# Scaling all rows of W1 and W3 on ScalarE in the preparation of an adaLN block

## The diff under test

ScalarE scales all four row tiles of each group. GpSimd's function for its three tiles goes, with its calls and its semaphore, and TensorE waits for ScalarE's signal alone.

```diff
-ACT_SCALED = 1
...
             def prep_w13(g):
                 pe.wait_ge(w13_scaled, g + 1)
-                pe.wait_ge(w13_scaled_too, g + 1)
...
             def scale_w13(g):
 
                 act.wait_ge(w13_pow2, g + 1)
-                for k in range(ACT_SCALED):
+                for k in range(G):
                     n = g * G + k
                     ins = act.activation(stage[g % 4][:, k], stage[g % 4][:, k], ACT.Copy, scale=s13[:, n:n + 1])
                 ins.then_inc(w13_scaled, 1)
...
-            def scale_w13(g):
-
-                pool.wait_ge(w13_pow2, g + 1)
-                for k in range(ACT_SCALED, G):
-                    n = g * G + k
-                    rows = stage[g % 4][:, k]
-                    ins = pool.tensor_tensor(rows, rows, s13[:, n:n + 1].to_broadcast([P, D]), ALU.mult)
-                ins.then_inc(w13_scaled_too, 1)
...
-            scale_w13(0)
             for j in range(J):
-                for g in w13_of(j):
-                    if g + 1 < 2 * GROUPS:
-                        scale_w13(g + 1)
```

More of the change, by code:

```diff
@@ L186, in adaln_block @@
         scales, win_hi, wout_hi, win_split = map(sem, ("scales", "win_hi", "wout_hi", "win_split"))
-        w13_norms, w13_pow2, w13_scaled, w13_scaled_too, w13_turned, w13_hi, w13_lo = map(sem, (
-            "w13_norms", "w13_pow2", "w13_scaled", "w13_scaled_too", "w13_turned", "w13_hi", "w13_lo"))
+        w13_norms, w13_pow2, w13_scaled, w13_turned, w13_hi, w13_lo = map(sem, (
+            "w13_norms", "w13_pow2", "w13_scaled", "w13_turned", "w13_hi", "w13_lo"))
         w2_tail_in = [sem("w2_chunk2_in"), sem("w2_chunk3_in")]
```

## The computation

```python
def _L0_ffn_ref(x, W1, W2, W3):
    up_gate = jnp.einsum('bsd,hd->bsh', x, W1)
    up_lin = jnp.einsum('bsd,hd->bsh', x, W3)
    hidden = jax.nn.silu(up_gate) * up_lin
    hidden = fwht(hidden)
    out = jnp.einsum('bsh,dh->bsd', hidden, W2)
    return out
...
h = _layernorm(x, axis=-1) * (1 + ca) + sa
x = x + ga * _L0_attn_ref(h, L0_attn_W_in, L0_attn_b_in, L0_attn_W_out, L0_attn_b_out, L0_attn_gamma, L0_attn_beta)
h = _layernorm(x, axis=-1) * (1 + cb) + sb
x = x + gb * _L0_ffn_ref(h, L0_ffn_W1, L0_ffn_W2, L0_ffn_W3)
return x
```

## Baseline

| what | before |
|---|---|
| time, median of 3 runs | 2896.56 us (2895.29 to 2896.61) |
| profiled execution, its own time | 2894.41 us |
| span of the profiled execution | 2892.6 us |
| busy PE | 2765.3 us, 96% |
| busy DVE | 1745.4 us, 60% |
| busy ACT | 741.0 us, 26% |
| busy POOL | 539.6 us, 19% |

### Its profile

How to read it: one execution, slowest core, us unless ns; L and a number is a source line. 1 busy time by engine, 2 the same in 40 slices (tenths; PEclk the granted TensorE clock), 3 DMA queues, 4 the chain that set the end, 5 groups by cost and what they waited for, 6 DMA issues and landing times.

```text
span 2892.6 us, 38503 instructions
## 1 busy us (share of the span) xinstructions
PE 2765.3 (96%) x12748; PEld 1268.8 (44%) x12748; DVE 1745.4 (60%) x4408; ACT 741.0 (26%) x1270; POOL 539.6 (19%) x566
## 2 busy tenths in 40 slices
PE   5556999999999999999999999999999999999999
PEld 2323444444444444444444444444444444444444
DVE  5988657474755747475674747466574747657521
ACT  4532222222222222222122222222222222222211
POOL 1362212111121212112121211112121111212111
PEclk9778999999999999999999999999999999999999
DMA  7302012030302113030211203031110303011010
GB/s 248 124 24 75 16 56 56 23 89 5 92 15 67 44 27 84 9 102 1 85 27 51 61 12 99 1 92 20 55 56 22 89 5 92 15 58 52 23 41 15
DMA packets 190988, 153.67 MB, mean 53 GB/s; under 512 B 141360, under 2 KB 142640, under 8 KB 188192
## 3 DMA queue, kind: packets, MB, share of 16 engines
q1 hardware_dynamic: 190752, 150.61, 18.1%
HBM read 83.27 MB, written 33.75 MB: 40 GB/s over the span
## 4 chain that ended last, share of the span: by engine, by line
PE 91%; DVE 5%; issue 2%; DMA 0%; POOL 0%; SPq 0%; ACT 0%; POOLq 0%; DVEq 0%; ACTq 0%
PE lin_ps L439 8%; PE lin_ps L440 8%; PE lin_ps L441 8%; PE gate_ps L439 8%; PE acc L462 8%; PE acc L463 8%; PE acc L464 8%; PE gate_ps L440 8%; PE gate_ps L441 8%; PE bank L439 7%; PE bank L440 7%; PE bank L441 7%; DVE w L651 1%; PE bank L478 0%; DVE rs_t L701 0%
## 5 line engine op out<-in xcount | busy, mean ns | idle before, releaser
L1174 POOL TENSOR_TENSOR hl<-hid,hl 128x512 f16<-128x512 f32 x256 | 309.5, 1209 | 1813.1 <-ACT hl L1052 1813.1
L911 DVE SCALAR_TENSOR_TENSOR hid<-lin_ps,u,hid 128x512 f32<-128x512 f32 x256 | 192.1, 751 | 511.5 <-PE lin_ps L441 466.9
L439 PE MATMUL gate_ps<-h2t,w 128*128 128x512 f16 x1024 | 388.8, 380 | 12.4 <-DVE h2t L904 12.4
L440 PE MATMUL gate_ps<-h2t,w 128*128 128x512 f16 x1024 | 388.8, 380 | 0.0
L441 PE MATMUL gate_ps<-h2t,w 128*128 128x512 f16 x1024 | 388.8, 380 | 0.0
L439 PE MATMUL lin_ps<-h2t,w 128*128 128x512 f16 x1024 | 388.1, 379 | 0.3 <-DVE hid L911 0.3
L462 PE MATMUL acc<-w2t,hl 128*128 128x512 f16 x1024 | 388.1, 379 | 0.1
L440 PE MATMUL lin_ps<-h2t,w 128*128 128x512 f16 x1024 | 388.1, 379 | 0.0
L441 PE MATMUL lin_ps<-h2t,w 128*128 128x512 f16 x1024 | 388.1, 379 | 0.0
L463 PE MATMUL acc<-w2t,hl 128*128 128x512 f16 x1024 | 388.1, 379 | 0.0
L464 PE MATMUL acc<-w2t,hl 128*128 128x512 f16 x1024 | 388.1, 379 | 0.0
(11 more groups left out here) (213 smaller groups left out, 3645.3 us busy)
## 6 DMA issues: line engine op xcount, KB each, us to landing
xa<-in_L_attn_X SPq DMA_DIRECT2D x16, 1024.0 KB, 5.5
x_rows<-xa SPq DMA_DIRECT2D x64, 256.0 KB, 2.1
xb<-x_rows SPq DMA_DIRECT2D x16, 1024.0 KB, 4.8
block_out<-xb SPq DMA_DIRECT2D x64, 256.0 KB, 2.1
w2t<-in_L_ffn_W SPq DMA_DIRECT2D x8, 1024.0 KB, 6.1
ca<-mod_rows SPq DMA_DIRECT2D x32, 256.0 KB, 5.0
sa<-mod_rows SPq DMA_DIRECT2D x32, 256.0 KB, 5.2
w<-in_L_wmod SPq DMA_DIRECT2D x6, 1024.0 KB, 13.8
```

What stands on the lines that cost most here:

```text
L439: pe.matmul(ps, lh, rh, start=k == 0, stop=False)
L440: pe.matmul(ps, lh, rl, start=False, stop=False)
L911: dve.scalar_tensor_tensor(hid[:], lin_ps[:], u3[:, j:j + 1], hid[:], ALU.mult, ALU.mult).then_inc(hid_done, 1)
L1174: pool.tensor_tensor(hl[:, j % 2, 1], hid[:], hl[:, j % 2, 0], ALU.subtract).then_inc(lo_done, 1)
```

## Measured

New time over old: 0.9972, so close to no change.

| what | before | after |
|---|---|---|
| time, median of 9 runs each | 2895.46 us | 2886.47 us |
| range | 2894.02 to 2896.61 us | 2885.72 to 2889.22 us |
| profiled execution: its own span | 2892.6 us | 2884.0 us |

The ratio of the two is 0.9972, with a 95% interval of 0.9963 to 0.9981: the changed kernel is faster. The medians lie 9.0 us apart, the spans of the two profiled executions 8.6 us; the interval reaches from 5.5 to 10.7 us.

The account below looks back on a forecast made before the run. The prediction took VectorE's chain to bound the preparation, handing over to a steady part where TensorE is busy nearly all the time. Gains of 8.9 + 2.9 = 11.8 us, less 1.3 us, gave 2886.0 us, range 2882.0 to 2892.0.

Parts of the forecast that it names:

- VectorE bounds the preparation: From about 57 to 110 us VectorE runs without a gap, so its gain or loss there moves the kernel's time.
- The stalls beside groups 0 to 4: VectorE's operations on SBUF stretch beside GpSimd's scalings up to 110 us; removing these excesses gains 8.9 us.
- the step that failed: Slots of groups 5, 6 and 7: the 0.7 us stall removed and the new wait for high halves cancel, net 0.
- In slot 7, where GpSimd's last scaling went: After 152.35 us GpSimd's W2 transform steps start 3.1 us earlier, and VectorE's small steps come free about 2.9 us earlier.
- The 1.3 us taken off: Deduction from the summed gain for modulation vector loads and waits on ScalarE that a faster VectorE meets: 1.3 us.
- The way to a slower kernel that was named: Stretched operations not GpSimd's doing: only ScalarE's 1.9 us in three slots remains, +5.6 us, 2902 us; slower by over 0.2%: 0.05.

## Review

### Why the prediction was right, and the step of it that failed

The main cause: GpSimd's scalings of W1 and W3 stalled VectorE, which sets the pace of the preparation (the first 265 us, in which the weights are scaled, turned and split), and without them VectorE gets through the first five of the eight groups of row tiles 8.9 us sooner. The last three groups bring nothing net. With GpSimd put back to the same scalings on a tile that nobody reads, and all scaling that counts on ScalarE, the kernel took 2897.74 us, against 2895.04 us before the change and 2886.47 us with it: the gain does not come from an earlier end of the scaling, but from GpSimd standing still.

- VectorE bounds the preparation, and what it gains there moves the end of the kernel. This held: it started the steady part, all that follows the preparation, 9.08 us sooner, and the span of the profiled execution shrank by 8.6 us.
- The stalls beside groups 0 to 4 were put at 8.9 us by taking each stretched operation's time less that of the same operation alone. Measured: 3.09 + 2.06 + 1.67 + 2.41 = 9.23 us. The difference lies in groups 0 and 1, where the same sum over the trace of before gives 3.09 us and the prediction counted 2.8. With the change made for these five groups alone the kernel took 2887.54 us, 0.9971 of the time before, against 0.9972 for the whole change.
- "In the slots of groups 5, 6 and 7 ... the stall that goes (0.7 us) and the new wait about cancel, net 0." The slots are the stretches of the preparation into which attention work is laid between the groups; each scales the group after its own. This is the step that failed. The stall went (0.75 us) and the wait for the high halves of the weights, which ScalarE copies, came (0.76 us idle, 0.85 us against the work of before), as foreseen. But ScalarE's three further scalings push back all that stands behind them in its queue, and there the squared norms of the group after next, from which VectorE makes that group's scales, come right behind the high halves; VectorE wants them as soon as it has subtracted. That second wait, 1.34 us in slot 5 and 1.41 us in slot 6, was not seen, and the two slots cost 3.0 us where nothing was forecast. With the change for groups 5, 6 and 7 alone the kernel took 2895.62 us against 2895.04 us, no gain; with the whole change and these norms moved to earlier idle time of ScalarE, the two waits for norms were gone and it took 2884.14 us.
- In slot 7, where GpSimd's last scaling went, its steps of W2's transform start sooner and stall VectorE for a shorter time; 2.9 us were forecast and 2.38 us measured. GpSimd's additions did end 3.0 us sooner against VectorE's work (at 154.96 us, 9.83 us ahead of before, where VectorE came into the slot 6.84 us ahead); but at that moment VectorE had three small steps more to go than before, 0.6 us.
- The 1.3 us taken off for the loads of the modulation vectors and for waits on ScalarE: the changed kernel shows no wait for those loads (one of 0.44 us shows where groups 0 to 4 alone were changed), and 0.32 us for norms of group 3, so ScalarE's idle time up to group 4 was not quite enough. About 1.0 us of the allowance stood unused against the 3.0 us of the step that failed.
- That 2886.0 us were forecast and 2886.47 us measured is in part luck. The forecast gain was 10.5 us; the medians lie 9.0 us apart, and the terms measured above add up to 8.1 us (9.23 - 0.32 - 3.04 + 2.38, less 0.14 at the start of the steady part). The forecast was taken from 2896.56 us, the median of three runs of the kernel before; nine runs have a median of 2895.46 us, from which the same sum gives 2885.0 us. Of the profiled lead 0.97 us is, besides, only how the first loads fell.
- The way to a slower kernel that was named, stretched operations that are not GpSimd's doing (2902 us), did not come about: they went when its scalings went and came back with them.

The Trainium skill states, in "SBUF — State Buffer", section "Who interferes with whom": "A DVE instruction with two SBUF inputs contends with a GpSimd instruction that reads SBUF". The traces agree: the modulations, with both tensors in SBUF, go from 3.08 to 1.41 us, while the subtraction with one input in PSUM takes 2.47 us beside a scaling of GpSimd (at 117.11 us, before) and 2.48 us without one. Two inputs are not needed for a stall here: a step of the reciprocal root that reads one tensor of 128x4 took 0.97 us beside a scaling and takes 0.17 us without.

### What to carry to other kernels

Where GpSimd works beside a VectorE that sets the pace, price a GpSimd instruction by what VectorE's operations on SBUF lose beside it, not by who waits for its output: compare one operation's length in slots with GpSimd's work and without. When work goes to another engine, read on in that engine's queue: what stands behind the added work, and who wants that next, not only the signal that the work itself gives. And a change made for a part of the groups shows which of them pay: here five of eight bring all of the gain, and the other three nothing.

### What the runs showed of the hardware

In these traces the stall follows the length of GpSimd's instruction and not the size of VectorE's. Beside scalings of about 1.0 us each a step on 128x4 lost 0.80 us, and each of the two modulations of 128x512 lost 0.84 us on average. One and the same product of 128x128 (the last step of the rotation) took 0.29 us with GpSimd idle, 1.04 us where GpSimd began a row of scalings of about 1.0 us each, and 2.35 us where it began a row of additions of W2's transform of about 2.35 us each. The scalings of the second case, in the kernel before:

```profile
116.00 3.08 POOL L1182 TENSOR_TENSOR h2t<-h2t,s 128x512 f32<-128x512 f32 x3
```

Operations on four or two columns, 0.17 us alone, take 0.97 us beside the former and up to 2.27 us beside the latter. So long GpSimd instructions cost small VectorE operations most, measured by their own length: in slot 7 of the changed kernel two such small steps still take 1.70 and 2.27 us.
